# Who sends the distances, how the gates are chained and split, and how the last expert is stored, in a fused attention and mixture-of-experts kernel

## The chip, the cores and the metric

The kernel runs on all 8 cores of one Trainium2 chip. Each core computes 4 of the 32 batches and holds all weights; nothing passes between cores. The metric is the device time in microseconds of the slowest core: 132.36 us, the median of 3 runs (132.27 to 132.59).

## The reference, cut to what matters

`x` and `ctx` are 32 x 128 x 256 in float32. First every batch is aligned by dynamic time warping: a 128 x 128 matrix of distances, a cost recursion over it, a walk back along the cheapest path, and a sum of context rows into the positions of the path. Then come a layer norm and nine experts (one shared, eight routed, the two best of eight per token).

```
xn = layernorm(x)
D = sqrt(max(|ctx|^2 + |xn|^2 - 2 ctx @ xn.T, 0))
R[i, j] = D[i, j] + min(R[i-1, j], R[i, j-1], R[i-1, j-1])
i_idx, j_idx, valid = backtrack(R)              # from the last corner to the first
aligned = zeros.at[j_idx].add(ctx[i_idx] * valid)
x = x + tanh(g_xattn) * aligned
X = layernorm(x)
logits = X @ routing_W.T + expert_bias
act = sqrt(softplus(logits))
combine = act where expert in top_2(act) else 0      # per token
shared = silu(X @ sW1 + sb1) @ sW2 + sb2
routed = sum_e combine[e] * (silu(X @ rW1[e] + rb1[e]) @ rW2[e] + rb2[e])
x = x + tanh(g_ffn) * (shared + routed)
```

## The kernel before

The program is written by hand for each engine: one function per engine, each a fixed list of instructions that wait on semaphores (`wait_ge`) and raise them (`then_inc`). Nothing is reordered, so an instruction also waits for all that stand ahead of it in its list. Partitions hold tokens in the dense parts. `B` is 4, the batches of a core; `NE` is 9, the experts, of which index 0 is the shared one.

1. **Distances.** TensorE makes the products, VectorE and ScalarE turn them into distances; ScalarE's roots (`roots`, line 526) come in three groups, batch 0, batches 1 and 2, and batch 3, and write `Dst`. The recursion wants the two halves of each batch on few partitions, so eight transfers (`send`, line 315) carry `Dst` to `Dall`: 4 issued by SyncE, 3 by GpSimd, 1 by ScalarE. VectorE waits for all eight before its first step.
2. **Recursion** on VectorE, 70 rows (lines 1321 to 1330), with path tables made beside it on TensorE and ScalarE; all engines prepare expert products (`made`) and weights in the gaps. Products are kept as pairs of float16, a high part and a rest; GpSimd makes each rest with the helper `low` (line 405).
3. **Walk**: 63 look-ups one behind the other on VectorE (line 1383). They give for each row the last context position.
4. **Masks and second norm.** TensorE turns the walk's result (`pHigh`, `pLow`), VectorE compares positions with it (lines 1389 to 1396), and TensorE multiplies the masks with context rows and with routing products. VectorE takes statistics (`stats2`, `moments2`), GpSimd the variance with its epsilon (485) and its power -1/2, `rstd2` (487).
5. **Routing.** On VectorE: logits `lg` (1427 to 1434), `mag` (1438), with ScalarE the softplus, `max` over eight columns for the two best, one-hot masks `oh` and `oh2`, the gates. GpSimd takes the square root of the two best values (`root`, 490) beside it.
6. **Split of the gates.** The gates are cut into three bfloat16 parts and laid side by side in `cf` through `cfb` (1484 to 1490); TensorE turns `cf` into `cfT` (1136), from which a small matmul spreads each expert's gates over the partitions (`gate_rows`, 1120).
7. **Experts.** For expert s: `hidden(s)` on TensorE, `normalised(s)` on VectorE (1444), `silu(s)` on ScalarE (795), `gated(s)` on VectorE (1499), `high_halves(s)` on ScalarE (802), `low` on GpSimd, and `second(s)` on TensorE (1107): 12 matmuls, three for each batch, that add into the four outputs `pY`. Outputs of batches 0 and 1 share one PSUM bank, those of 2 and 3 another. `second(0)` is cut in pieces around the transposes of `cf`.
8. **Output.** VectorE adds the residual for two batches at a time (1512), SyncE stores two batches at a time (344).

`raise_clock(n)` is n matmuls whose result nobody reads.

## Time and profile before

| | |
|---|---|
| median of 3 runs | 132.36 us (132.27 to 132.59) |
| profiled execution | 132.03 us, slowest core (6) spans 130.2 us |
| spans of the cores | 128.2 to 130.2 us, granted TensorE clock 0.863 to 0.881 |
| busy on core 6 | PE 99.6 us, PEld 72.2, DVE 104.3, ACT 92.0, POOL 62.3 |
| the chain that ended last, by engine | DVE 49%, PE 32%, DMA 5%, issue 4%, POOL 4%, ACT 3% |
| DMA | 4.45 MB in 6349 packets, 5808 of them on the queue of SyncE |

The span is what one core's instructions cover, from first to last; the time of the execution has about 1.8 us around it. PE is TensorE's matmuls, PEld its weight loads, DVE VectorE, ACT ScalarE, POOL GpSimd, SPq and ACTq the queues of SyncE and ScalarE. Busy shares over the whole span say little here, as each stage has its own limit; the chain says which engine's work ended each wait. "issue" in the chain is time for which the profile shows nothing that was waited for.

### The profile page before, as it was taken

What the parts mean: (1) busy time and instruction counts of PE and PEld (TensorE: products, weight loads), DVE (VectorE), ACT (ScalarE), POOL (GpSimd) and SP (SyncE); (2) the same over time, 40 slices, a digit from 0 to 9 for tenths busy, and PEclk for the clock granted to TensorE, in tenths of its full rate; (3) what the DMA queues carried; (4) which work ended last, traced back from release to release, by engine and by line L of the source; (5) the groups of instructions that cost most, each with busy time, mean ns of one, the idle gap of its engine ahead of it and who ended that gap; (6) DMA issues with size and microseconds to landing.
All of it is one profiled execution on the core that took longest, in us unless ns stands there. A gap on an engine that the chain in (4) does not pass through costs nothing.

```text
span 130.2 us, 2879 instructions; the slowest of 8 cores (128.2 to 130.2 us)
## 1 busy us (share of the span) xinstructions
PE 99.6 (76%) x781; PEld 72.2 (55%) x781; DVE 104.3 (80%) x736; ACT 92.0 (71%) x231; POOL 62.3 (48%) x107
## 2 busy tenths in 40 slices
PE   3999620079985265489939999997898998999980
PEld 3899620077434152446717564354587996686760
DVE  6587596499969999999998999999958599886231
ACT  3455777096379998876787999996776584977400
POOL 7459089012860000000003999999994252585620
PEclk9999985555599955558997799999999999999999
DMA  3889943000000000000000000000000000000004
GB/s 101 194 229 232 293 65 36 4 3 0 3 0 0 0 3 0 0 8 0 0 3 5 0 3 0 0 0 9 2 5 0 0 5 0 0 5 0 0 0 161
DMA packets 6349, 4.45 MB, mean 34 GB/s; under 512 B 1232, under 2 KB 6310, under 8 KB 6334
## 3 DMA queue, kind: packets, MB, share of 16 engines
q1 hardware_dynamic: 5808, 3.97, 11.7%
q10 hardware_dynamic: 334, 0.19, 0.8%
q0 software_dynamic: 192, 0.11, 0.7%
q8 instruction: 6, 0.10, 0.3%
q14 instruction: 9, 0.07, 0.2%
HBM read 3.43 MB, written 0.52 MB: 30 GB/s over the span
## 4 chain that ended last, share of the span: by engine, by line
DVE 49%; PE 32%; DMA 5%; issue 4%; POOL 4%; ACT 3%; DVEq 0%; POOLq 0%
DVE junk L1383 16%; PE bank L1107 9%; DMA Dall<-Dst 5%; PE bank L825 5%; DVE RL L1297 4%; DVE arena L1330 4%; PE bank L932 4%; DVE arena L1321 4%; DVE arena L1327 3%; PE bank L924 3%; DVE run_min L1305 3%; DVE run_min L1283 3%; DVE LF L1288 2%; PE bank L864 2%; ACT Dst L526 2%
## 5 line engine op out<-in xcount | busy, mean ns | idle before, releaser
L1383 DVE SCALAR_TENSOR_TENSOR junk<-bank,VZ,table 128x128 f32<-128x128 f32 x63 | 22.1, 350 | 2.4
L405 POOL TENSOR_TENSOR b2rest<-b,b2part 9x256 f32<-9x256 f32 x1 | 0.7, 657 | 32.1 <-ACT b2part L676 32.1
L1327 DVE TENSOR_TENSOR_SCAN arena<-arena,Dall 128x33 f32<-128x33 f32 x70 | 14.9, 213 | 0.0
L405 POOL TENSOR_TENSOR Dall<-xnT,Dall 128x512 f16<-128x512 f32 x9 | 10.4, 1156 | 8.1 <-ACT Dall L802 6.7
L1321 DVE TENSOR_TENSOR arena<-arena 128x32 f32<-128x32 f32 x70 | 11.9, 170 | 2.9 <-DMA Dall<-Dst 2.8
L609 ACT ACTIVATE run_add<-LF 128x64 f16<-128x64 f16 x35 | 9.1, 261 | 7.1 <-DVE LF L1288 6.9
L1107 PE MATMUL bank<-w,Dall 128*128 128x256 f16 x108 | 13.0, 273 | 0.1
L955 PE MATMUL bank<-RL,spreadM 128*128 128x128 f16 x64 | 10.7, 247 | 2.2 <-DVE RL L1297 2.1
L405 POOL TENSOR_TENSOR made<-xn,made 128x384 f16<-128x384 f32 x13 | 11.7, 909 | 0.1
L1107 PEld LDWEIGHTS bank<-w,Dall 128*128 128x128 f16 x108 | 10.0, 98 | 2.6 <-issue 1.2
L566 ACT CAST made<-bank 128x384 f16<-128x384 f32 x24 | 11.4, 474 | 0.0
L1297 DVE TENSOR_TENSOR_SCAN RL<-run_add,run_min 128x66 f16<-128x66 f16 x35 | 9.8, 279 | 1.2 <-ACT run_add L609 1.1
L956 PE MATMUL bank<-RL,spreadM 128*128 128x128 f16 x64 | 10.7, 248 | 0.0
L618 ACT ACTIVATE table<-bank 128x512 f16<-128x512 f32 (+1 forms) x17 | 9.7, 576 | 1.3 <-PE bank L956 1.3
L825 PE MATMUL bank<-ident,ones 128*128 128x128 f32 x38 | 8.6, 360 | 2.2 <-POOL ones L360 2.2
L1330 DVE STREAM_SHUFFLE arena<-arena 128x1 f32<-128x1 f32 x68 | 9.8, 144 | 0.0
L898 PE MATMUL bank<-w,xTs 128*128 128x384 f16 x24 | 9.3, 387 | 0.3 <-ACT w L571 0.3
L924 PE MATMUL bank<-ident,sq 128*128 128x128 f32 x16 | 3.8, 431 | 7.4 <-ACT sq L545 7.4
L899 PE MATMUL bank<-w,xTs 128*128 128x384 f16 x24 | 9.1, 377 | 0.0
L900 PE MATMUL bank<-w,xTs 128*128 128x384 f16 x24 | 9.0, 376 | 0.0
L955 PEld LDWEIGHTS bank<-RL,spreadM 128*128 128x128 f16 x64 | 6.9, 109 | 3.7 <-DVE RL L1297 3.4
L825 PEld LDWEIGHTS bank<-ident,ones 128*128 128x128 f32 x38 | 7.4, 262 | 2.8 <-POOL ones L360 2.2
(305 smaller groups left out, 331.7 us busy)
## 6 DMA issues: line engine op xcount, KB each, us to landing
w1f<-L_ffn_rW SPq DMA_DIRECT2D x2, 512.0 KB, 7.7
w2f<-L_ffn_rW SPq DMA_DIRECT2D x1, 1024.0 KB
xt<-x SPq DMA_DIRECT2D x4, 128.0 KB, 3.9
out<-sq SPq DMA_DIRECT2D x2, 256.0 KB, 2.3
ct<-ctx SPq DMA_DIRECT2D x3, 128.0 KB, 4.8
Dall<-Dst SPq DMA_DIRECT2D x4, 35.0 KB
ct<-ctx ACTq DMA_DIRECT2D x1, 128.0 KB, 3.3
w1f<-L_ffn_sW SPq DMA_DIRECT2D x1, 128.0 KB, 5.5
```

The source lines that it names most:

```text
L405: return nc.gpsimd.tensor_tensor(o, whole, high, ALU.subtract)
L566: nc.scalar.copy(item_half(n, 0), item_bank(n)).then_inc(high_r, 1)
L618: nc.scalar.activation(table[:, rows, :].rearrange("p i (q w) -> p q i w", q=QB), pTab[g % 3].rearrange("p q (i w) -> p q i w", i=GROUP)[: ...
L825: nc.tensor.matmul(o, ones[:, :], ident[:, :], start=True, stop=True)
L955: nc.tensor.matmul(pTab[g % 3][:, q, :], spreadM[:, 0, q, :], RL[:, rows, 0:W], start=True, stop=False)
L956: mm = nc.tensor.matmul(pTab[g % 3][:, q, :], spreadM[:, 1, q, :], RL[:, rows, 1:W + 1], start=False, stop=True)
L1107: mm = nc.tensor.matmul(pY[k], halves[:, s % 3, a, S * k:S * k + S], w2[:, b, (s - 1) % NE, :], start=(s == 0 and k % 2 == 0 and (a, b) == ...
L1297: nc.vector.tensor_tensor_scan(RL[:, rows, :].rearrange("p t w -> p (t w)"), run_add[:, rows, :].rearrange("p t w -> p (t w)"), run_min[:, ...
L1321: nc.vector.tensor_tensor(M[:, t, 1:W + 1], R[:, t, 1:W + 1], R[:, t, 0:W], ALU.min).then_inc(mrow, 1)
L1327: nc.vector.tensor_tensor_scan(R[:, t + 1, :], M[:, t, :], Dall[:, :, t], BIG, ALU.min, ALU.add).then_inc(costs, 1)
L1330: nc.vector.stream_shuffle(M[:, t + 1, 0:1], R[:, t, W:W + 1], shift[1]).then_inc(mrow, 1)
L1383: nc.vector.scalar_tensor_tensor(out=junk[:, :], in0=far_iota, scalar=VH[:, i + 1:i + 2], in1=table[:, i, :], op0=ALU.is_le, op1=ALU.mult, ...
```

## The change

Six edits in one program:

- The eight sends are dealt out anew: GpSimd sends both halves of batch 0 and the first of batch 1, SyncE the second of batch 1 and batch 2, ScalarE both halves of batch 3.
- VectorE's first comparison waits for a new semaphore `vH`, raised when `pHigh` is done, and no longer for `pLow` too.
- The variances go from GpSimd to VectorE (`variances`). The routing scale is applied before `rstd2`, and the last step of `lg` is cut into four, one a batch, of which two wait for the first half of `rstd2`.
- A subtraction of `oh` from `oh2` goes; the gates are the maximum of both and no longer the sum. The three casts of the split become `tensor_tensor` operations, of which the second no longer waits for the residual `res`.
- On TensorE `raise_clock(2)` goes, and all of `second(0)` for batches 2 and 3 stands behind the transposes of `cf`.
- The last expert runs over the batches in the order 0, 2, 1, 3, its third and fourth batch wait until VectorE has read the output that shares their bank, and each batch is finished by VectorE and stored on its own, by SyncE and ScalarE in turn.

```diff
+        LAST_ORDER = (0, 2, 1, 3)
+
+        def store(eng, n):
+            k = LAST_ORDER[n]
+            eng.wait_ge(o_r, n + 1)
+            eng.dma_start(o_v[:, k, :], ot[:, k, :]).then_inc(o_out, 16)
...
         def _(sync):
-            for b in range(B // 2):
-                for side in range(2):
-                    send(sync, b, side, dall[0])
+            for b, side in ((1, 1), (2, 0), (2, 1)):
+                send(sync, b, side, dall[0])
...
-            for k in range(0, B, 2):
-                sync.wait_ge(o_r, k // 2 + 1)
-                sync.dma_start(o_v[:, k:k + 2, :], ot[:, k:k + 2, :]).then_inc(o_out, 16)
-            sync.wait_ge(o_out, 16 * (B // 2))
+            for n in (0, 2):
+                store(sync, n)
+            sync.wait_ge(o_out, 16 * B)
...
         def _(pool):
-            for b, side in ((2, 0), (2, 1), (3, 0)):
+            for b, side in ((0, 0), (0, 1), (1, 0)):
                 send(pool, b, side, dall[1])
...
-                pool.wait_ge(mv2_r, 2 * h + 2)
-                nc.gpsimd.tensor_scalar(var3[:, two], mv2[:, two, 1], unscale2[:, 0:1], LN_EPS, ALU.mult, ALU.add).then_inc(ve2, 1)
                 pool.wait_ge(ve2, h + 1)
...
         def _(act):
-            send(act, 3, 1, dall[2])
+            for side in range(2):
+                send(act, 3, side, dall[2])
...
+            for n in (1, 3):
+                store(act, n)
...
         def _(pe):
             nc.tensor.matmul(pHigh, VZ[:, HS + 1:3 * HS + 1], ident[:, 0::QUAD], start=False, stop=True,
-                             skip_group_check=True)
+                             skip_group_check=True).then_inc(vH, 1)
...
-                for k in batches:
+                for n, k in enumerate(LAST_ORDER if s == NE - 1 else batches):
+                    if s == NE - 1 and n >= 2:
+                        pe.wait_ge(o_r, n - 1)
...
-            pe.wait_ge(rB_r, 2)
-            raise_clock(2)
...
-            pe.wait_ge(pre_r, 2)
-            second(0, (B // 2,), False)
-            pe.wait_ge(rt, 4)
+            pe.wait_ge(rB_r, 2)
+            pe.wait_ge(rt, 5)
             for k in range(B):
                 mm = nc.tensor.transpose(pC[:, S * k:S * k + S], cf[:, k, :], identb[:, :])
             mm.then_inc(cfT_ps, 1)
-            second(0, range(B // 2 + 1, B), False)
+            pe.wait_ge(pre_r, 2)
+            second(0, range(B // 2, B), False)
...
         def _(dve):
-            dve.wait_ge(vT, 1)
+            dve.wait_ge(vH, 1)
...
+            def variances(h):
+                two = slice(2 * h, 2 * h + 2)
+                dve.wait_ge(mv2_r, 2 * h + 2)
+                dve.wait_ge(prep_c, 4)
+                nc.vector.tensor_scalar(var3[:, two], mv2[:, two, 1], unscale2[:, 0:1], LN_EPS, ALU.mult, ALU.add).then_inc(ve2, 1)
...
-            dve.wait_ge(rs2, 2)
-            nc.vector.tensor_tensor(lgs[:, 1, :, :], lgs[:, 0, :, :], rstd2[:, :].unsqueeze(2).to_broadcast([P, B, E]),
-                                    ALU.mult).then_inc(lg_r, 1)
+            nc.vector.tensor_scalar(lgs[:, 1, :, :], lgs[:, 0, :, :], back[:, 1:2], None, ALU.mult).then_inc(lg_r, 1)
             dve.wait_ge(lg_r, 2)
+            for k in range(B):
+                dve.wait_ge(rs2, k // 2 + 1)
+                nc.vector.scalar_tensor_tensor(out=lg[:, k, :], in0=lgs[:, 1, k, :], scalar=rstd2[:, k:k + 1],
+                                               in1=ebias[:, :], op0=ALU.mult, op1=ALU.add).then_inc(lg_r, 1)
...
-            link(nc.vector.tensor_tensor(oh2[:, :, :], oh2[:, :, :], oh[:, :, :], ALU.subtract))
...
-            nc.vector.tensor_tensor(gate[:, :, :], oh[:, :, :], oh2[:, :, :], ALU.add).then_inc(rt, 1)
+            nc.vector.tensor_tensor(gate[:, :, :], oh[:, :, :], oh2[:, :, :], ALU.max).then_inc(rt, 1)
...
-            nc.vector.tensor_copy(cfb[:, :, 2:5, :], gate[:, :, :].unsqueeze(2).to_broadcast([P, B, 3, E])).then_inc(rt, 1)
+            gates3 = gate[:, :, :].unsqueeze(2).to_broadcast([P, B, 3, E])
+            nc.vector.tensor_tensor(cfb[:, :, 2:5, :], gates3, gates3, ALU.max).then_inc(rt, 1)
             dve.wait_ge(rt, 2)
-            link(nc.vector.tensor_tensor(res[:, :, :], gate[:, :, :], cfb[:, :, 2, :], ALU.subtract))
-            nc.vector.tensor_copy(cfb[:, :, 1:6:4, :], res[:, :, :].unsqueeze(2).to_broadcast([P, B, 2, E])).then_inc(rt, 1)
-            dve.wait_ge(rt, 3)
-            link(nc.vector.tensor_tensor(res[:, :, :], res[:, :, :], cfb[:, :, 1, :], ALU.subtract))
-            nc.vector.tensor_copy(cfb[:, :, 0, :], res[:, :, :]).then_inc(rt, 1)
+            nc.vector.tensor_tensor(res[:, :, :], gate[:, :, :], cfb[:, :, 2, :], ALU.subtract).then_inc(rt, 1)
+            nc.vector.tensor_tensor(cfb[:, :, 1:6:4, :], gate[:, :, :].unsqueeze(2).to_broadcast([P, B, 2, E]),
+                                    cfb[:, :, 2:4, :], ALU.subtract).then_inc(rt, 1)
+            dve.wait_ge(rt, 4)
+            nc.vector.tensor_tensor(cfb[:, :, 0, :], res[:, :, :], cfb[:, :, 1, :], ALU.subtract).then_inc(rt, 1)
...
+            for n, k in enumerate(LAST_ORDER):
+                dve.wait_ge(x1_r, k + 1)
+                dve.wait_ge(y_r, n + 1)
+                nc.vector.scalar_tensor_tensor(out=ot[:, k, :], in0=pY[k], scalar=outg[:, 1:2], in1=xt[:, k, :],
+                                               op0=ALU.mult, op1=ALU.add).then_inc(o_r, 1)
```

VectorE's list from the first statistics of the second norm to `mag`. Before:

```order
L1402 BN_STATS st<-bank 128x6 [waits al] x2
L1406 BN_AGGR mv<-st 128x2 [waits st2_r] x2
L1402 BN_STATS st<-bank 128x6 [waits al] x2
L1406 BN_AGGR mv<-st 128x2 [waits st2_r] x2
L1427 TENSOR_TENSOR lgs<-bank,tokens_lg 128x32 [waits lg_ps]
L1430 TENSOR_TENSOR lgs<-lgs,rstd 128x32 [waits rs2,lg_r]
L1434 SCALAR_TENSOR_TENSOR lg<-lgs,back,ebias 128x32 [waits prep_c,lg_r]
L1438 SCALAR_TENSOR_TENSOR mag<-lg 128x32 [waits lg_r]
```

After:

```order
L1408 BN_STATS st<-bank 128x6 [waits al] x2
L1412 BN_AGGR mv<-st 128x2 [waits st2_r] x2
L1418 TENSOR_SCALAR var<-mv,unscale 128x2 [waits prep_c,mv2_r]
L1408 BN_STATS st<-bank 128x6 [waits al] x2
L1412 BN_AGGR mv<-st 128x2 [waits st2_r] x2
L1418 TENSOR_SCALAR var<-mv,unscale 128x2 [waits prep_c,mv2_r]
L1437 TENSOR_TENSOR lgs<-bank,tokens_lg 128x32 [waits lg_ps]
L1439 TENSOR_SCALAR lgs<-lgs,back 128x32 [waits lg_r]
L1443 SCALAR_TENSOR_TENSOR lg<-lgs,rstd,ebias 128x8 [waits rs2,lg_r]
L1443 SCALAR_TENSOR_TENSOR lg<-lgs,rstd,ebias 128x8 [waits rs2] x3
L1446 SCALAR_TENSOR_TENSOR mag<-lg 128x32 [waits lg_r]
```

The two variances stand behind their aggregates, the second pair of statistics behind the first of them, and the work that needs `rstd2` is cut into four small steps.

VectorE's list from the last mask of the two best (`oh2`, printed as `oh`) to the first product of the gated experts. Before:

```order
L1470 TENSOR_TENSOR oh<-eq,sorted_key 128x32 [waits sort_r]
L1472 TENSOR_TENSOR oh<-oh 128x32 [waits chain]
L1474 SCALAR_TENSOR_TENSOR oh<-oh,hscale,root 128x32 [waits pw,chain]
L1477 SCALAR_TENSOR_TENSOR oh<-oh,hscale,root 128x32
L1480 TENSOR_TENSOR gate<-oh 128x32 [waits chain]
L1444 TENSOR_TENSOR arena<-bank,Dall 128x512 [waits rB_r,h_ps]
L1484 CAST cf<-gate 128x4x24 [waits rt]
L1486 TENSOR_TENSOR res<-gate,cf 128x32 [waits rt]
L1487 CAST cf<-res 128x4x2x8 [waits chain]
L1489 TENSOR_TENSOR res<-res,cf 128x32 [waits rt]
L1490 CAST cf<-res 128x4x8 [waits chain]
```

After (lines have moved by 8 to 14):

```order
L1478 TENSOR_TENSOR oh<-eq,sorted_key 128x32 [waits sort_r]
L1481 SCALAR_TENSOR_TENSOR oh<-oh,hscale,root 128x32 [waits pw,chain]
L1484 SCALAR_TENSOR_TENSOR oh<-oh,hscale,root 128x32
L1487 TENSOR_TENSOR gate<-oh 128x32 [waits chain]
L1452 TENSOR_TENSOR arena<-bank,Dall 128x512 [waits rB_r,h_ps]
L1492 TENSOR_TENSOR cf<-gate 128x4x24 [waits rt]
L1494 TENSOR_TENSOR res<-gate,cf 128x32 [waits rt]
L1495 TENSOR_TENSOR cf<-gate,cf 128x4x2x8
L1498 TENSOR_TENSOR cf<-res,cf 128x4x8 [waits rt]
```

One link is gone ahead of the two products with `root`; the first cast has become a `TENSOR_TENSOR` from the gates, and the part of 4x2x8 no longer follows a wait of its own.

TensorE's list from the end of the last `hidden` ahead of the gates. Before:

```order
L825 MATMUL bank<-ident,ones 128x128 [waits rB_r]
L825 MATMUL bank<-ident,ones 128x128
L1128 MATMUL bank<-ident,gate 128x128 [waits rt,pre_r]
L1128 MATMUL bank<-ident,gate 128x128 x3
L1107 MATMUL bank<-w,Dall 128x256 [waits w2l_r,hl_r,pre_r]
L1107 MATMUL bank<-w,Dall 128x256 x2
L1136 MATMUL bank<-identb,cf 51x128 [waits rt]
L1136 MATMUL bank<-identb,cf 51x128 x3
L1107 MATMUL bank<-w,Dall 128x256 [waits w2l_r,hl_r]
L1107 MATMUL bank<-w,Dall 128x256 x2
L1107 MATMUL bank<-w,Dall 128x256 [waits w2l_r,hl_r,hs_r]
L1107 MATMUL bank<-w,Dall 128x256 x5
```

After:

```order
L1088 MATMUL bank<-mask,made 128x128 x2
L1134 MATMUL bank<-ident,gate 128x128 [waits rt,pre_r]
L1134 MATMUL bank<-ident,gate 128x128 x3
L1141 MATMUL bank<-identb,cf 51x128 [waits rt,rB_r]
L1141 MATMUL bank<-identb,cf 51x128 x3
L1116 MATMUL bank<-w,Dall 128x256 [waits w2l_r,hl_r,pre_r]
L1116 MATMUL bank<-w,Dall 128x256 x5
L1116 MATMUL bank<-w,Dall 128x256 [waits w2l_r,hl_r,hs_r]
L1116 MATMUL bank<-w,Dall 128x256 x5
```

The two filler matmuls are gone, and the three matmuls of `second(0)` ahead of the transposes now stand behind them, in one run with the next three.

## Rows read from the trace of the kernel before

**Rows 1.** The chain in order of time: start us, us, what.

```profile
18.27 6.14 DMA Dall<-Dst
...
24.49 0.20 DVE arena L1321
```

**Rows 2.** Timeline, the sends: start us, us, engine, line, op, out<-in, [idle before].

```profile
13.65 3.41 SPq L315 DMA_DIRECT2D Dall<-Dst  x4
...
15.93 1.13 SPq L315 DMA_DIRECT2D Dall<-Dst  x2
...
16.59 2.44 POOL L315 DMA_DIRECT2D Dall<-Dst  x3 [3.38 <-ACT Dst L526]
...
17.31 0.66 ACTq L315 DMA_DIRECT2D Dall<-Dst  x1
...
20.31 1.35 DVE L1278 SCALAR_TENSOR_TENSOR made<-w1f 128x1152 f32<-128x1152 f32 x1
```

**Rows 3.** GpSimd's three sends to `Dall`, issue to landing.

```profile
DMA to landing us min/median/max: 3.4/4.1/6.1
```

**Rows 4.** The chain at TensorE's matmuls ahead of the mask products.

```profile
96.55 0.23 PE bank L1038 x2
...
98.50 0.11 PE bank L1052
```

**Rows 5.** Timeline, second layer norm to `mag`.

```profile
99.83 0.27 POOL L485 TENSOR_SCALAR var<-mv,unscale 128x2 f32<-128x2 f32 x1 [1.67 <-DVE mv L1406]
...
100.18 0.72 POOL L487 TENSOR_TENSOR rstd<-var,neghalf 128x2 f32<-128x2 f32 x1
...
100.30 0.30 DVE L1406 BATCH_NORM_AGGREGATE mv<-st 128x2 f32<-128x6 f32 x2
...
102.56 0.19 DVE L1438 SCALAR_TENSOR_TENSOR mag<-lg 128x32 f32<-128x32 f32 x1
```

**Rows 6.** Timeline, the routing chain to the gates.

```profile
104.40 1.64 POOL L490 TENSOR_TENSOR root<-sorted_sp,half 128x8 f32<-128x8 f32 x1 [2.45 <-DVE sorted_sp L1457]
...
106.22 0.19 DVE L1472 TENSOR_TENSOR oh<-oh 128x32 f32<-128x32 f32 x1
...
106.45 0.25 DVE L1474 SCALAR_TENSOR_TENSOR oh<-oh,hscale,root 128x32 f32<-128x32 f32 x1
```

**Rows 7.** Timeline, the split of the gates beside GpSimd.

```profile
107.26 1.15 POOL L405 TENSOR_TENSOR Dall<-xnT,Dall 128x512 f16<-128x512 f32 x1 [1.22 <-ACT xnT L808]
...
107.61 0.87 DVE L1484 CAST cf<-gate 128x96 bf16<-128x96 f32 x1
...
109.21 0.19 DVE L1490 CAST cf<-res 128x32 bf16<-128x32 f32 x1
```

**Rows 8.** Timeline in the look-ups, a two-input step beside GpSimd.

```profile
83.04 0.91 POOL L405 TENSOR_TENSOR made<-cT,made 128x384 f16<-128x384 f32 x1
...
83.33 0.64 DVE L1377 TENSOR_TENSOR outg<-gtanh,wback 128x2 f32<-128x2 f32 x1
```

**Rows 9.** ScalarE's DMA queue from 17.9 to 25: packets, MB, share of 16 engines.

```profile
q10 hardware_dynamic: 132, 0.04, 5.9%
```

**Rows 10.** The chain on TensorE behind the split.

```profile
109.45 0.41 PE bank L1136 x4
...
121.16 4.71 PE bank L1107 x42
```

**Rows 11.** Timeline of the end, and the two stores from issue to landing.

```profile
125.96 1.41 DVE L1512 SCALAR_TENSOR_TENSOR sq<-bank,outg,xt 128x512 f32<-128x512 f32 x2 [4.02 <-PE bank L1107]
...
126.74 1.04 SPq L344 DMA_DIRECT2D out<-sq  x2
...
DMA to landing us min/median/max: 2.2/2.3/2.4
```

**Rows 12.** Stretches: busy us of PE, PEld, DVE, ACT, POOL; PEclk, DMA share, GB/s.

```profile
69.80:73.20 3.40, 3.40 (x26) 1.71 (x23) 3.01 (x19) 3.34 (x11) 2.49 (x4) 0.50 0.03 5
...
95.00:131.00 36.00, 30.32 (x314) 24.61 (x312) 21.49 (x68) 19.91 (x35) 16.99 (x20) 1.00 0.05 16
```

More of the change, by code:

```diff
@@ L1507, in _ @@
                     normalised(s + 2)
-            for h in range(B // 2):
-                two = slice(2 * h, 2 * h + 2)
-                dve.wait_ge(x1_r, 2 * h + 2)
-                dve.wait_ge(y_r, 2 * h + 2)
-                nc.vector.scalar_tensor_tensor(out=ot[:, two, :], in0=bank[Y_BANK[h]][:, :].rearrange("p (k d) -> p k d", k=2),
-                                               scalar=outg[:, 1:2], in1=xt[:, two, :], op0=ALU.mult,
-                                               op1=ALU.add).then_inc(o_r, 1)
+            for n, k in enumerate(LAST_ORDER):
[3 more added lines that the diff above has]
+                                               op0=ALU.mult, op1=ALU.add).then_inc(o_r, 1)
 _SHARED = ['g_xattn', 'g_ffn', 'L0_ffn_routing_W', 'L0_ffn_expert_bias', 'L0_ffn_sW1', 'L0_ffn_sb1',
```

32 lines of the change are left out of this document (13 added, 19 removed).

## The prediction

> **What bounds the kernel now.** I read the chain of work that ended last in order of time first, then the timeline at its changes of engine, then the queues. The reader is to see a relay with one runner at a time. VectorE waits for the eight transfers that carry the distances from `Dst` to `Dall`: its first step of the path recursion starts at 24.49 us, released by a transfer that GpSimd issued at 18.27 [rows 1, 2]. From there to the masks the chain is nearly all VectorE (recursion, then 63 table look-ups), and no edit touches that stretch. Behind it come masks, second layer norm, routing chain and split gates, until TensorE starts to turn them at 109.45. From then until 125.87 the chain names TensorE alone [rows 10]: what this stretch waits for decides the rest. Last come two steps on VectorE and two stores [rows 11].
>
> The sum is made against the profiled execution (130.2 us of span on its slowest core, 132.03 us of time, 1.8 us around the span); the median before is 132.36. I carry savings over to the median.
>
> **The eight sends.** In numbers SyncE goes from 4 to 3, GpSimd stays at 3, ScalarE goes from 1 to 2; what changes is who carries which batch. GpSimd now gets batch 0, ready at 13.6 (SyncE's first send is at 13.65), and half of batch 1; its third waits for the roots of batches 1 and 2, so it starts at 16.59, as its first did, and the two behind it, up to 18.27, are gone [rows 2]. A send of GpSimd lands 3.4, 4.1 (median) or 6.1 us after its issue [rows 3]. The last issue is now ScalarE's second, at 17.31 + 0.66 = 17.97. With GpSimd's landing times as bounds, it lands between 21.4 and 24.1, against 24.41 now (18.27 + 6.14). The recursion could start no earlier than 21.66, where VectorE ends its squares of `w1` (20.31 + 1.35) [rows 2]. So the bounds are -0.3 to -2.8 us, if ScalarE's queue is no slower than GpSimd's; the second rival has the other side. No row shows two sends behind each other on ScalarE's queue, so I take the slow end, -0.30, as that row is nearest in load. The second issue delays ScalarE's table load and squares behind it by 0.66; VectorE first needs ScalarE again inside the recursion, behind 24.49, so I cost it at nothing; with that cover gone it would be the 0.66.
>
> **The `vH` semaphore** releases the first comparison two small matmuls earlier. It saves nothing: the chain comes to TensorE's first mask matmul (98.50) out of TensorE's own queue, not out of VectorE [rows 4]; the matmuls of the token parts hide the comparison. Without that cover it would be worth the 0.4 of two matmul pairs like the one at 96.55.
>
> **Variances on VectorE, and the logits.** GpSimd's two variances (0.27 each and about 0.08 of hand-over) leave its queue [rows 5]. On VectorE the first starts at about 99.77, right behind the aggregate, and I give it 0.15 (0.19 is the price of 32 columns [rows 6]); GpSimd's first power starts at 100.02 instead of 100.18. VectorE's statistics of batches 2 and 3 move back by 0.2, so the aggregates that ended at 100.60 end at 100.80, the second variance at 100.98, and the second power runs from 101.08 to 101.80, where it was 101.25 to 101.97 by the same sum. Then only the two halves of the last `lg` step stand between the power and `mag`: from 101.89 on, the second 0.13 behind, with its end at 102.24 (a step with a scalar from memory takes 0.25 for 32 columns [rows 6], 0.22 for 8). `mag` starts at 102.27 instead of 102.56: -0.29. The bounds are 0 (the four small steps cost what the two wide ones did) and -0.45 (they follow as closely as the cheapest tiny ones).
>
> **The chain to the gates.** The removed subtraction is one link of 0.22 (106.22 to 106.45). GpSimd's power `root` must not take its place: it ended at 106.04, now 105.75; the step that waits for it started at 106.45 and would now start at 105.94, so 0.1 of room is left [rows 6]. The gates are ready 0.51 earlier.
>
> **The split of the gates is where I choose.** The cast of the gates took 0.87 us for 96 columns and ended at 108.48, just behind GpSimd's subtraction (107.26 to 108.41) [rows 7]. The casts that follow, with GpSimd idle, fit four links into 0.92 us (108.48 to 109.40). So the cast was held up by GpSimd. The change turns it into a `tensor_tensor` with both inputs in SBUF. Is that form free of it? The timeline has one: at 83.33 `outg`, a `TENSOR_TENSOR` of 2 columns with both inputs in SBUF, took 0.64 us and ended at 83.97, right behind a GpSimd subtraction that ran to 83.95 [rows 8]. So I expect the new form to wait too. The Trainium skill (SBUF — State Buffer, "Who interferes with whom") says that a VectorE instruction with two SBUF inputs contends with a GpSimd instruction that reads SBUF; the two rows agree.
>
> Who is first? GpSimd's subtraction follows the first expert's ScalarE chain, which hangs on `mag` and comes about 0.27 earlier: 106.99 to 108.14. The new copy comes behind the second normalised product, 0.51 earlier: 107.10. GpSimd wins by 0.11. Were it the other way, VectorE's next link would be caught instead, so the order matters little. The copy then ends at 108.21, and instead of four links (0.92) there are about two and a half (residual and second part follow without a wait between them, then the third part): 0.55. The last part is done at 108.76 instead of 109.40: -0.63.
>
> **TensorE's order takes part of it back.** Before, three of the twelve matmuls of `second(0)` ran while TensorE waited for the split. Now all twelve stand behind the transposes. 42 take 4.71 [rows 10], 0.112 each, so three are 0.34 more on the path, and the gain here is 0.63 - 0.34 = 0.29. If the copy is held up less, this price stays. `raise_clock(2)` goes from an idle stretch; at nothing. The rest up to 125.87 is TensorE's own work without gaps, so it only shifts.
>
> **The last expert.** The 42nd of its last 48 matmuls ends at 125.87 [rows 10], 0.112 each, so batch 0, three matmuls earlier, is done at 125.53. VectorE's step has 256 columns instead of 512 (0.74 [rows 11]), about 0.48, next one 0.40 behind: 125.62 to 126.10 for batch 0, to 126.50 for batch 2. TensorE now waits for the reader of the same bank: batch 1 runs 126.17 to 126.70, batch 3 126.57 to 127.10. VectorE ends batch 3 at 127.67 instead of 127.37: +0.30. The last store carries half the bytes: of the 2.2 to 2.4 us from issue to landing [rows 11] I estimate 0.5 less, and 0.06 more for ScalarE's issue. Net -0.14, between +0.3 (the store's time is all latency) and -0.4.
>
> **Sum:** 0.30 + 0.29 + 0.14 = 0.73 us: the profiled time would go from 132.03 to 131.3, and the median from 132.36 to 131.63. I forecast 131.6.
>
> **Rivals.**
> *The split is free of GpSimd.* For it: most two-input steps of VectorE run at their usual length. Against it: the row of `outg`. Then the copy ends at 107.36 and the third part at 107.93; the transposes are bound by TensorE's gate matmuls (107.99 against 109.45), and with the 0.34 that leaves 1.1 instead of 0.29: 130.8.
>
> *The sends come late: slower.* Both hardware queues now get their first send at 15.93 or later, where SyncE had two out from 13.65 [rows 2]. ScalarE's queue took 5.9% of 16 engines over 7.1 us for 132 packets, 51 ns each [rows 9]. How many engines share the rows of one send no row says; it may be few. If four serve them, one send of 128 rows costs 1.63 us; the first of the five lands at 15.93 + 3.4 = 19.3, the last four sends later, 25.8: +1.35 against 24.49 instead of -0.30. The time is 132.36 + 1.35 - 0.43 = 133.3. From a start of the recursion at 25.3 on it decides the sign; 2.3 us (15.93 less 13.65) bounds the loss. Against it: the same five sends existed before. The Trainium skill (DMA: Bandwidth & Descriptors, "Why a DMA increments its semaphore by 16 and not by 1") says that the number of engines is the largest up to 16 that divides the slowest dimension of both sides; here 128 and 4, so four engines, for this reason a real contender.
>
> *GpSimd's queue was the brake.* If ScalarE's second send lands as the median (4.1), at 22.1, the recursion starts 2.3 earlier, of which the preparations of TensorE and ScalarE, which have their own pace, may eat a part; with 1.3 kept the time is 130.6.
>
> *The clock falls.* TensorE's granted clock is full from 95 us on, and half in a stretch of 3.4 us that ends at 73.2 [rows 12]. Such a stretch in the tail would cost 1.7: 133.3. Against it: TensorE now idles less between the gates and the transposes than before.
>
> *Nothing to see.* The sends even out and the tail gives 0.2 to 0.4: 132.1.
>
> **Numbers.** Forecast 0.43; free split 0.08; late sends 0.20; sends much earlier 0.15; clock 0.02; nothing 0.12. Differences under 0.3% (0.4 us) can't be told from no change, so the forecast case itself, centred 0.3 beyond that bound, gives a fifth to "same". Faster: 0.34 + 0.08 + 0.15 = 0.57; same: 0.09 + 0.12 = 0.21; slower: 0.20 + 0.02 = 0.22. The range is 130.3 to 133.1; the likeliest case has 131.1 to 132.1 of its own.
>
> **What would show it.** Right: the recursion starts 0 to 0.6 earlier relative to the roots, and ScalarE's send is the last; the copy of the gates lasts 0.9 to 1.1 us and ends with GpSimd's subtraction; transposes 0.6 earlier; twelve matmuls in one run behind them; gaps on TensorE between the last batches. Wrong: a copy of about 0.25 us; a start of the recursion beyond 25; any half clock behind 95 us.

## The result, and the profile after

The changed kernel took 133.85 us (median of 8 runs, 132.9 to 136.72), the kernel before 132.48 beside it: a ratio of 1.0118, 95% interval 1.0085 to 1.0151. It is 1.2% slower, where 0.6% faster was forecast. In some runs (the one of 136.72 among them) some cores had TensorE at a lower clock through the tail; ratios leave such runs out, and stage lengths behind the recursion's start leave such cores out.

The page of the changed kernel (slowest core, 0): span, granted clock in 40 slices, DMA packets, queues, and the chain's shares by engine.

```profile
span 132.3 us, 2879 instructions; the slowest of 8 cores (130.2 to 132.3 us)
...
PEclk9999965555579755556999599999999999999999
...
DMA packets 6381, 4.45 MB, mean 34 GB/s; under 512 B 1264, under 2 KB 6342, under 8 KB 6366
...
q1 hardware_dynamic: 5420, 3.67, 11.0%
q10 hardware_dynamic: 754, 0.49, 1.8%
...
DVE 46%; PE 32%; DMA 10%; issue 4%; ACT 4%; SPq 2%; POOL 1%; ACTq 1%; DVEq 0%
```

Against the table of before, DMA in the chain has doubled from 5% to 10%, and VectorE's share fell from 49% to 46%. The clock is full from the 24th slice on: the clock rival did not happen. The sends of the same core, from the timeline, with the first step of the recursion:

```profile
14.03 1.66 POOL L315 DMA_DIRECT2D Dall<-Dst  x2 [1.19 <-ACT Dst L530]
...
15.79 2.36 SPq L315 DMA_DIRECT2D Dall<-Dst  x3
15.99 0.96 POOL L315 DMA_DIRECT2D Dall<-Dst  x1 [0.30 <-ACT Dst L530]
...
17.11 1.41 ACTq L315 DMA_DIRECT2D Dall<-Dst  x2
...
26.08 0.19 DVE L1327 TENSOR_TENSOR arena<-arena 128x32 f32<-128x32 f32 x1 [4.58 <-DMA Dall<-Dst]
```

and the two pieces of the chain ahead of that step:

```profile
17.11 0.67 ACTq L315
...
17.82 8.14 DMA Dall<-Dst
```

ScalarE's second send is out of its engine at 17.8, about where I had it, and lands 8.14 us later, where I had allowed 3.4 to 6.1 [rows 3]. VectorE starts at 26.08 instead of 24.49 [rows 1, 2], after 4.58 us of waiting. On the mean core (the mean of the eight) ScalarE's second send lands at 25.98; on core 2 SyncE's last one lands behind it.

Stage by stage, from the same rows on all eight cores (means, us). The start is that of the first scan, 0.23 behind the first step.

| stage | before | after | difference | forecast |
|---|---|---|---|---|
| start of the recursion | 24.24 | 26.41 | +2.17 | -0.30 |
| to the first statistics | 73.39 | 73.28 | -0.11 | 0 |
| to `mag` | 3.81 | 3.60 | -0.21 | -0.29 |
| to the gates | 4.33 | 4.11 | -0.22 | -0.22 |
| to the third part of the split | 2.51 | 2.46 | -0.05 | -0.12 |
| to the end of VectorE's last step | 17.97 | 18.66 | +0.69 | +0.64 |
| to the end | 3.07 | 2.61 | -0.46 | -0.44 |
| span | 129.32 | 131.13 | +1.81 | -0.73 |

All steps but the first come out within 0.11 us of the forecast. The whole miss stands in the first row. (The five other kernels below that deal whole sends in this way start the scan at 26.01 to 26.45.) SyncE's first send is issued at 15.79, where before two were on their way from 13.65 [rows 2]. Between `mag`'s inputs and the tail the trace reads as predicted. Second layer norm to `mag`, core 0 (columns as in [rows 5]):

```profile
101.88 0.23 DVE L1418 TENSOR_SCALAR var<-mv,unscale 128x2 f32<-128x2 f32 x1
...
102.19 0.72 POOL L491 TENSOR_TENSOR rstd<-var,neghalf 128x2 f32<-128x2 f32 x1 [1.92 <-DVE var L1418]
...
103.02 0.23 DVE L1418 TENSOR_SCALAR var<-mv,unscale 128x2 f32<-128x2 f32 x1
...
103.33 0.70 POOL L491 TENSOR_TENSOR rstd<-var,neghalf 128x2 f32<-128x2 f32 x1 [0.41 <-DVE var L1418]
...
103.65 0.77 DVE L1443 SCALAR_TENSOR_TENSOR lg<-lgs,rstd,ebias 128x8 f32<-128x8 f32 x4
...
104.46 0.19 DVE L1446 SCALAR_TENSOR_TENSOR mag<-lg 128x32 f32<-128x32 f32 x1
```

A variance takes 0.23, where I had given 0.15, the powers still 0.7, and between the second power's end (104.03) and `mag` only the last small steps are left. The split:

```profile
108.57 0.19 DVE L1487 TENSOR_TENSOR gate<-oh 128x32 f32<-128x32 f32 x1
...
109.16 1.15 POOL L411 TENSOR_TENSOR Dall<-xnT,Dall 128x512 f16<-128x512 f32 x1 [1.22 <-ACT xnT L813]
109.28 1.15 DVE L1492 TENSOR_TENSOR cf<-gate 128x96 bf16<-128x96 f32 x1
...
110.83 0.20 DVE L1498 TENSOR_TENSOR cf<-res,cf 128x32 bf16<-128x32 f32 x1
...
111.18 0.38 PE L1141 MATMUL bank<-identb,cf 128*51 128x128 bf16 x4 [1.14 <-DVE cf L1498]
...
111.50 1.48 PE L1116 MATMUL bank<-w,Dall 128*128 128x256 f16 x12
```

The copy starts 0.12 behind GpSimd's subtraction, lasts 1.15 and ends 0.12 behind it. The twelve matmuls follow the transposes in one run. The end:

```profile
123.13 4.76 PE L1116 MATMUL bank<-w,Dall 128*128 128x256 f16 x42
...
127.67 0.88 DVE L1518 SCALAR_TENSOR_TENSOR sq<-bank,outg,xt 128x256 f32<-128x256 f32 x2 [3.69 <-PE bank L1116]
128.18 1.51 SPq L323 DMA_DIRECT2D out<-sq  x2
...
128.21 0.90 PE L1116 MATMUL bank<-w,Dall 128*128 128x256 f16 x6 [0.32 <-DVE sq L1518]
128.58 1.52 ACTq L323 DMA_DIRECT2D out<-sq  x2
...
128.82 0.88 DVE L1518 SCALAR_TENSOR_TENSOR sq<-bank,outg,xt 128x256 f32<-128x256 f32 x2 [0.27 <-PE bank L1116]
```

42 matmuls, a wait, then three and three, each group behind VectorE's reading of the bank; VectorE ends at 129.70.

### The profile page after: what moved, and what is told of

It reads as the page before. It is cut to its first block, busy times and chain, and to the rows that moved or that the text cites. A ratio compares the mean times of both kernels' runs of the same rounds, so it can differ in the third digit from the quotient of the medians.

```text
span 132.3 us, 2879 instructions; the slowest of 8 cores (130.2 to 132.3 us)
## 1 busy us (share of the span) xinstructions
PE 100.1 (76%) x777; PEld 71.9 (54%) x777; DVE 106.2 (80%) x741; ACT 92.0 (70%) x231; POOL 61.2 (46%) x105
## 4 chain that ended last, share of the span: by engine, by line
DVE 46%; PE 32%; DMA 10%; issue 4%; ACT 4%; SPq 2%; POOL 1%; ACTq 1%; DVEq 0%
DVE junk L1389 16%; PE bank L1116 9%; DMA Dall<-Dst 6%; PE bank L1088 5%; DVE RL L1303 4%; PE bank L939 4%; DVE arena L1336 4%; DVE arena L1327 4%; DMA xt<-x 3%; DVE arena L1333 3%; PE bank L931 3%; DVE run_min L1311 3%; DVE run_min L1289 3%; ACT Dst L530 2%; DVE LF L1294 2%
## 5 line engine op out<-in xcount | busy, mean ns | idle before, releaser
L962 PE MATMUL bank<-RL,spreadM 128*128 128x128 f16 x64 | 11.1, 253 | 2.2 <-DVE RL L1303 2.1
L963 PE MATMUL bank<-RL,spreadM 128*128 128x128 f16 x64 | 11.1, 254 | 0.0
L832 PE MATMUL bank<-ident,ones 128*128 128x128 f32 x34 | 7.7, 362 | 2.2 <-POOL ones L366 2.2
L905 PE MATMUL bank<-w,cTs 128*128 128x384 f16 x24 | 7.9, 329 | 1.1 <-ACT xn L555 0.7
```

The costliest lines, as they stand in the source:

```text
L905: nc.tensor.matmul(o, lhsT(0, i), rhs(0, i), start=(i == 0), stop=False)
L962: nc.tensor.matmul(pTab[g % 3][:, q, :], spreadM[:, 0, q, :], RL[:, rows, 0:W], start=True, stop=False)
L963: mm = nc.tensor.matmul(pTab[g % 3][:, q, :], spreadM[:, 1, q, :], RL[:, rows, 1:W + 1], start=False, stop=True)
```

## The experiments

**1. The sends alone, both ways.** `old_sends` is the changed kernel with the old dealing:

```diff
-            for b, side in ((1, 1), (2, 0), (2, 1)):
+            for b, side in ((0, 0), (0, 1), (1, 0), (1, 1)):
                 send(sync, b, side, dall[0])
-            for b, side in ((0, 0), (0, 1), (1, 0)):
+            for b, side in ((2, 0), (2, 1), (3, 0)):
                 send(pool, b, side, dall[1])
-            for b, side in ((3, 0), (3, 1)):
+            for b, side in ((3, 1),):
                 send(act, b, side, dall[2])
```

VectorE's counts of landings go with it, here and below.

> The changed kernel with the eight sends dealt as before (SyncE four, GpSimd three, ScalarE one); all else as changed. If the sends alone made the loss: the recursion starts on the mean core at 24.2 us as before (26.4 with the change), and the time is below the kernel before by what the other edits give, 0.25 us by the two traces (31.69 - 31.44 from the first statistics to the end) to 0.43 by my forecast: 131.9 to 132.2. If something else of the change slows the front (the new semaphore, the order of instructions), the start stays beyond 25 and the time near 133.8.

`new_sends_alone` is the kernel before with the new dealing.

> The kernel before with the new dealing of the sends alone. If the sends alone made the loss: the start at 26.4 on the mean core, 2.2 later than before, and a time 1.5 to 2.2 us above the kernel before, 134.0 to 134.7. If the loss needs the other edits: a start at 24.2 to 25 and no more than 0.5 above.

Measured: `old_sends` starts its scan at 24.36 on the mean core, and its time is 1.002 of before (0.998 to 1.006). `new_sends_alone` starts at 26.01 and takes 1.0165 (1.0104 to 1.0225, from three runs); on its core 0:

```profile
26.07 0.19 DVE L1321 TENSOR_TENSOR arena<-arena 128x32 f32<-128x32 f32 x1 [4.20 <-DMA Dall<-Dst]
```

So the sends alone made the loss. The rest of the change gives 0.36 us on the mean core (spans of 129.30 against 129.66 us over the cores of all runs, with standard errors of 0.10 and 0.07), near the 0.43 forecast for it. No gain shows in the time; the time goes by the slowest of eight cores, whose spans scatter by 0.9, which may hide it.

**2. Start, queue or capacity?** Three other dealings of the changed kernel, given by the same three lists: `first_early` and `four_and_four` (four hardware sends instead of five) and `one_queue`.

```diff
-            for b, side in ((1, 1), (2, 0), (2, 1)):                  # SyncE
+            for b, side in ((0, 0), (0, 1), (1, 0)):                  # first_early
+            for b, side in ((0, 0), (0, 1), (3, 0)):                  # four_and_four
+            for b, side in ((1, 1), (2, 0), (2, 1), (3, 0), (3, 1)):  # one_queue
-            for b, side in ((0, 0), (0, 1), (1, 0)):                  # GpSimd, as it is in one_queue
+            for b, side in ((1, 1), (2, 0), (2, 1)):                  # first_early
+            for b, side in ((1, 0), (1, 1), (2, 0), (2, 1)):          # four_and_four
-            for b, side in ((3, 0), (3, 1)):                          # ScalarE, as it is in first_early
+            for b, side in ((3, 1),):                                 # four_and_four; none in one_queue
```

> The changed kernel; SyncE sends both halves of batch 0 (ready at 13.6) and the first of batch 1, GpSimd the second of batch 1 and batch 2, ScalarE both halves of batch 3 as in the change. Five sends stay on the two hardware queues, only two of them start 2 us earlier. Theory A, the five share a few engines and need some 7.5 us together from the first packet (15.2 to 22.3 before, 17.15 to 24.9 changed, on core 0): the last packet at about 23, the recursion starts at 24.2 to 24.6, the time 131.9 to 132.5. Theory B, two sends one behind the other on ScalarE's queue need 8 us in any case: the start stays at 26, the time at 133.6.

> The changed kernel; SyncE sends both halves of batch 0 and the first of batch 3, ScalarE the second of batch 3, GpSimd four: batches 1 and 2. Theory A (a shared capacity of the hardware queues, 1.5 us a send): the hardware queues end one send earlier, at 21 to 22.5; the last is GpSimd's fourth, issued at about 19.3, landing 3.5 to 4.5 later, 22.8 to 23.8; the recursion starts at 23.2 to 24.2, at the best 1 us earlier than before, and the time is 130.9 to 131.9. Theory B (ScalarE's queue alone is slow with two): the same start, since it has one. If GpSimd's fourth send is as slow as its third was before (6.1 us), the start is at 25.4 and the time 133.

> The changed kernel with batch 3 sent by SyncE too, behind its three sends; ScalarE sends nothing, GpSimd as in the change. Five sends on hardware queues as in the change, the first just as late. Theory A (a few engines serve all hardware sends, whichever queue they are in; 7.5 us for five from the first packet): the recursion starts at 25.5 to 26.6 on the mean core, as with the change (26.4). Theory B (ScalarE's queue is what is slow): with that queue empty the start is at 24 to 25.

Measured, means of eight cores. The rows of the hardware sends are the 280-byte packets of the DMA records; GpSimd's queue has its rows in packets of 4200 and 560 bytes, and small ones beside them, of which the last is counted:

| kernel | first hardware row | last | GpSimd's last packet | scan starts | ratio |
|---|---|---|---|---|---|
| before | 15.37 | 22.92 | 22.98 | 24.24 | 1 |
| changed | 17.33 | 25.18 | 20.36 | 26.41 | 1.0118 |
| first_early | 15.47 | 23.16 | 23.19 | 24.69 | 1.0021 (0.9987 to 1.0054) |
| four_and_four | 15.47 | 23.27 | 23.49 | 25.65 | 1.0201 (1.0134 to 1.0269) |
| one_queue | 17.14 | 23.63 | 20.01 | 24.63 | one run, no ratio |

`first_early` moves two sends about 2 us ahead and wins 1.7 us back with two sends still on ScalarE's queue: theory B alone falls. Its core 0:

```profile
13.55 2.81 SPq L315 DMA_DIRECT2D Dall<-Dst  x3
...
17.22 1.26 ACTq L315 DMA_DIRECT2D Dall<-Dst  x2
...
24.74 0.19 DVE L1327 TENSOR_TENSOR arena<-arena 128x32 f32<-128x32 f32 x1 [3.17 <-DMA Dall<-Dst]
```

`one_queue` wins 1.8 back with the same late start: theory A alone falls too, as I had expected 25.5 to 26.6. On core 0 its last send is issued at the same time as in the change and lands 5.89 later instead of 8.14 (chain, then timeline):

```profile
17.85 5.89 DMA Dall<-Dst
```

```profile
23.76 0.19 DVE L1327 TENSOR_TENSOR arena<-arena 128x32 f32<-128x32 f32 x1 [2.93 <-DMA Dall<-Dst]
```

`four_and_four` went by its last sentence: GpSimd's fourth send landed at 25.34, and taking one away from the hardware queues brought nothing. Its ratio rests on three runs; on the mean core it spans 1.0 us more than before.

Neither theory counts GpSimd's transfers, and the same DMA records show them beside the others. From 18 to 19.5 us, while GpSimd's rows pass, the hardware rows pass at 58 to 72 a us in the six kernels with the change's dealing, and at 66 and 69 in the two with a single hardware queue (`one_queue`, and `act_queue` of experiment 4). From 20 to 22 us, with GpSimd's rows through, it is 95 to 117 on two queues, 133 and 138 on one. So the second queue costs its time behind GpSimd's transfers, and these slow the hardware rows on one queue and on two alike, as I read it: no run was without them.

**3. What a send is paid for.** Half the rows, then half the bytes a row:

```diff
-            eng.dma_start(Dall[lane:lane + QB, 1:W + 1, :], Dst[:, b, side, :])
+            eng.dma_start(Dall[lane:lane + QB, 1:W // 2 + 1, :], Dst[0:S // 2, b, side, :])   # half_rows
+            eng.dma_start(Dall[lane:lane + QB, 1:W + 1, 0:T // 2], Dst[:, b, side, 0:T // 2]) # half_bytes
```

> The changed kernel, each send carrying 64 rows of 280 bytes instead of 128 (the rest of the distances is left out; the steps behind it are the same). Theory A, the rows of the sends pass one after the other through a few engines: the 7.8 us that the hardware sends take on core 0 from first to last packet halve to 3.9, and the recursion starts at about 22.3 on the mean core, where VectorE's squares nearly bound it. Theory C, each send pays a fixed time whatever it carries: the start stays at 26.

> The changed kernel, each send carrying 128 rows of 140 bytes (the second half of the time steps is left out). If the number of rows sets the price (theory A as I hold it): the start stays at 26 to 26.4 on the mean core. If it is the bytes: about 22.3, as with half the rows.

Measured: with half the rows the hardware rows pass in 2.7 us (17.52 to 20.21) instead of 7.85, with half the bytes in 4.0 (17.06 to 21.06); the scan starts at 21.98 and 22.53. So it is transport, not a fixed wait per send, and that the number of rows alone sets the price is wrong: as many rows of half the bytes need half the time. But a whole row has no fixed price either, since half as many of them need a third of the time. Both edits also halve what GpSimd sends, so how much of each gain comes from that isn't separated. In `half_rows` the sends are hidden on core 0, VectorE goes from its squares into the recursion without a wait:

```profile
21.19 1.35 DVE L1284 SCALAR_TENSOR_TENSOR made<-w1f 128x1152 f32<-128x1152 f32 x1
...
22.47 0.18 DVE L1327 TENSOR_TENSOR arena<-arena 128x32 f32<-128x32 f32 x1
```

**4. ScalarE's queue by itself.** `act_queue` has all five hardware sends on ScalarE:

```diff
-            for b, side in ((1, 1), (2, 0), (2, 1)):
-                send(sync, b, side, dall[0])
...
-            for b, side in ((3, 0), (3, 1)):
+            for b, side in ((1, 1), (2, 0), (2, 1), (3, 0), (3, 1)):
                 send(act, b, side, dall[2])
```

> The changed kernel with all five hardware sends issued by ScalarE one behind the other (0.67 us each, from 17.1 to 20.4); GpSimd as in the change. If ScalarE's queue is slow in itself, 2.1 to 2.5 us a send: the last row at 28 or later, the recursion starts at 28.5 to 30. If it is the sharing of two queues that costs and one queue does 1.3 us a send: the last row at 24.5 to 25.3, bound by the first row at 18.5 and five sends, and the start at 25.5 to 26.3. ScalarE's squares of the weights come 2 us later and may show in the recursion.

Measured on core 0:

```profile
15.71 0.67 ACTq L315 DMA_DIRECT2D Dall<-Dst  x1
...
16.42 0.56 ACTq L315 DMA_DIRECT2D Dall<-Dst  x1
...
17.02 2.00 ACTq L315 DMA_DIRECT2D Dall<-Dst  x3
...
23.74 0.19 DVE L1327 TENSOR_TENSOR arena<-arena 128x32 f32<-128x32 f32 x1 [2.31 <-DMA Dall<-Dst]
```

The issues came 1.4 us earlier than I had written, since a send waits for its own roots only and ScalarE's sequencer issues it while the later roots are still being computed. The five took from 17.05 to 23.46 on the mean core, 6.4 us, as SyncE's five did alone (6.5), and the scan starts at 24.53. ScalarE's queue is not slow. Sharing costs: five late sends on two queues take 7.5 to 7.85 us in the six kernels that have them, 1.0 to 1.4 us longer than on either queue alone (one execution each).

**5. The split.** `low_waits` keeps GpSimd away from it:

```diff
                 pool.wait_ge(hi2_r, s + 1)
+                if s == 0:
+                    pool.wait_ge(rt, 5)
                 low(halves[:, s % 3, 1, :], hsc[:, s % HSC, :], halves[:, s % 3, 0, :]).then_inc(hl_r, 1)
```

> The changed kernel; GpSimd's first subtraction of the expert loop waits for the last part of the split (rt 5), so that GpSimd is idle while VectorE splits the gates. If that subtraction is what holds the first copy up (1.15 us, ending 0.12 behind it): the copy lasts 0.25, as a tensor_tensor of 96 columns alone, and the third part is done 0.9 us earlier behind the gates (1.56 instead of 2.46 on the mean core). TensorE then has to wait for the subtraction, which ends 1.2 us behind the third part, so the last matmul comes only 0.1 to 0.2 earlier. If the copy is long in itself (96 columns through a broadcast): 1.15 as before, and the last matmul comes 1.2 later.

On core 1:

```profile
107.89 0.19 DVE L1489 TENSOR_TENSOR gate<-oh 128x32 f32<-128x32 f32 x1
...
108.60 0.25 DVE L1494 TENSOR_TENSOR cf<-gate 128x96 bf16<-128x96 f32 x1
...
109.25 0.20 DVE L1500 TENSOR_TENSOR cf<-res,cf 128x32 bf16<-128x32 f32 x1
...
109.63 1.16 POOL L411 TENSOR_TENSOR Dall<-xnT,Dall 128x512 f16<-128x512 f32 x1 [2.38 <-DVE cf L1500]
```

The copy lasts 0.25 and the third part is done 1.57 behind the gates: GpSimd is what holds it. TensorE gains nothing, where 0.1 to 0.2 was expected, as it now waits for the subtraction: from the gates to its last matmul 20.59 us, 20.53 with the change.

**6. TensorE's order.** `piece_back` puts three matmuls ahead of the transposes again:

```diff
+            pe.wait_ge(pre_r, 2)
+            second(0, (B // 2,), False)
             pe.wait_ge(rt, 5)
             for k in range(B):
                 mm = nc.tensor.transpose(pC[:, S * k:S * k + S], cf[:, k, :], identb[:, :])
             mm.then_inc(cfT_ps, 1)
-            pe.wait_ge(pre_r, 2)
-            second(0, range(B // 2, B), False)
+            second(0, range(B // 2 + 1, B), False)
```

> The changed kernel with the first three matmuls of the shared expert's second product (batch 2) ahead of the transposes again. My forecast's step: they fit between the gate matmuls and the transposes (109.9 to 111.2 on core 0, with GpSimd's part ready at 110.3), the transposes start no later, and TensorE's last matmul comes 0.34 us earlier: from the end of the third part of the split to the last matmul 17.73 instead of 18.07 on the mean core. Rival: they delay the transposes, since they become ready only 0.7 us ahead of them: 0 to 0.2 gained.

On core 0:

```profile
107.75 0.49 PE L1116 MATMUL bank<-w,Dall 128*128 128x256 f16 x3 [0.53 <-POOL Dall L411]
...
108.27 0.41 PE L1143 MATMUL bank<-identb,cf 128*51 128x128 bf16 x4
...
108.61 1.16 PE L1116 MATMUL bank<-w,Dall 128*128 128x256 f16 x9
```

The transposes start no later (0.06 behind the third part), nine matmuls follow instead of twelve, and from the third part to VectorE's last step it is 18.26 instead of 18.66 us: 0.40 gained. Some of that is not the three matmuls: with the change the transposes start 0.15 behind the third part, 0.09 later than here.

**7. The end.** `old_tail` has the last expert as before; `split_first_pair_tail` has VectorE's steps as before but a store for each batch, and the split ahead of the second normalised product, with GpSimd's wait of `low_waits`.

```diff
-        LAST_ORDER = (0, 2, 1, 3)
+        LAST_ORDER = (0, 1, 2, 3)          # split_first_pair_tail
-            eng.wait_ge(o_r, n + 1)
+            eng.wait_ge(o_r, n // 2 + 1)   # split_first_pair_tail
-                    if s == NE - 1 and n >= 2:
-                        pe.wait_ge(o_r, n - 1)
...
-            normalised(1)                  # moved behind the split in split_first_pair_tail
...
-            for n, k in enumerate(LAST_ORDER):
+            for h in range(B // 2):        # both: the old step of two batches
```

> The changed kernel with the last expert as before: batches in order, two at a time on VectorE, two stores on SyncE. My forecast's term for this edit is -0.14 us (VectorE's last step +0.30, store -0.5, ScalarE's issue +0.06). From the end of the split's third part to the end of the span the changed kernel has 21.27 us on the mean core: this one would have 21.41; to VectorE's last step 18.35 instead of 18.66, and 3.07 behind it instead of 2.61. If separate stores gain nothing here (pair_tail's took 3.34 behind the last step): 21.0.

> The changed kernel with the wait of low_waits, and the split put ahead of the second normalised product; and with the last expert in the order 0, 1, 2, 3 again without waits between batches, VectorE adding two batches at a time (as before) but each batch stored on its own by SyncE and ScalarE. Split: the copy 0.25, the third part 0.95 us behind the gates instead of 2.46, the subtraction of GpSimd over 0.4 to 0.6 earlier than with the change; the start of the second product 0.4 to 0.6 earlier, if the second normalised product and what hangs on it have that much to spare; if not, it is eaten by gaps on TensorE before the second expert. Tail: TensorE ends 0.6 earlier, VectorE 0.3 earlier, the stores as short as with the change: from VectorE's last step to the end 2.6 as changed, 3.1 as before.

`old_tail`: from the third part to VectorE's last step 18.38 us, behind it 2.75 (four cores), so 21.13 in all; the nine kernels with the new end and the change's order on TensorE have 20.91 to 21.27. So the edit alone lies between 0.2 us of gain and 0.1 of loss. For `split_first_pair_tail`, core 2:

```profile
126.05 1.41 DVE L1520 SCALAR_TENSOR_TENSOR sq<-bank,outg,xt 128x512 f32<-128x512 f32 x2 [4.02 <-PE bank L1116]
126.83 1.01 SPq L323 DMA_DIRECT2D out<-sq  x2
126.83 1.04 ACTq L323 DMA_DIRECT2D out<-sq  x2
```

The two stores of a pair are now issued together, and the end comes 3.34 us behind VectorE's last step: more than with two whole stores (2.75 to 3.07) or staggered halves (2.25 to 2.61). Here halving a store paid only where no other half was issued with it; this rests on one execution, of eight cores. Its split had the copy at 0.26 and the third part 1.09 behind the gates, and TensorE began the second product 0.4 us earlier.

**8. Towards a better version.** `mixed_sends` uses both findings, with no send on ScalarE. Then the same once more, run more often (`mixed_timed`), with the split first as in `split_first_pair_tail`, and with the piece back.

```diff
-            for b, side in ((1, 1), (2, 0), (2, 1)):
+            for b, side in ((0, 1), (2, 0), (2, 1), (3, 0), (3, 1)):
                 send(sync, b, side, dall[0])
-            for b, side in ((0, 0), (0, 1), (1, 0)):
+            for b, side in ((0, 0), (1, 0), (1, 1)):
                 send(pool, b, side, dall[1])
```

> The changed kernel; GpSimd sends (0,0), (1,0), (1,1), SyncE (0,1), then batches 2 and 3, ScalarE nothing. The runs so far: from the first hardware row to the last 7.5 to 7.7 us on two queues wherever they start, 6.5 on one; GpSimd's three sends 4.6 us of rows, landing 1.6 behind. Expected: first row at 15.4, the last of SyncE at 22.0 to 22.6 (17.3 and four sends of 1.3), landing at 22.8 to 23.3; GpSimd's third issued at 16.9, landing at 21.5 to 22.5; the recursion starts at 23.0 to 23.6 on the mean core, 0.6 to 1.2 earlier than before. If queue sharing is not what costs (theory A alone, 7.6 us from the first row): 23.9 to 24.2.

On core 0:

```profile
13.43 4.74 SPq L315 DMA_DIRECT2D Dall<-Dst  x5
...
14.03 0.97 POOL L315 DMA_DIRECT2D Dall<-Dst  x1 [1.02 <-ACT Dst L530]
...
16.00 1.61 POOL L315 DMA_DIRECT2D Dall<-Dst  x2 [1.00 <-ACT Dst L530]
...
23.57 0.19 DVE L1327 TENSOR_TENSOR arena<-arena 128x32 f32<-128x32 f32 x1 [2.10 <-DMA Dall<-Dst]
```

> The changed kernel with the sends of mixed_sends and the split ahead of the second normalised product with GpSimd's first subtraction behind it; the end as changed. Sends: the recursion starts at 23.4 on the mean core, 0.83 earlier than before. Split: the second product starts 0.4 earlier than with the change. With the 0.25 to 0.43 of the other edits the mean core spans 1.5 us less than before, and the time is 130.7 to 131.3 against 132.4, a ratio of 0.987 to 0.992. If what the cores gain is taken back by the slowest of eight, as with old_sends (mean core -0.36, time +0.002 of it): 0.995.

> mixed_sends once more, timed. If the late sends are the whole cause of the loss and the rest of the change gives its 0.25 to 0.43 us: the recursion starts 0.8 us earlier than before, the mean core spans 1.0 to 1.2 us less than before, and the ratio is 0.990 to 0.994. If the slowest of eight takes part of it back, as with old_sends: 0.995 to 0.998.

> mixed_sends, and three matmuls of the shared expert's second product ahead of the transposes again. piece_back gave 0.40 us from the split's third part to VectorE's last step (18.26 against 18.66). Mean core 0.4 less than mixed_timed, 1.4 to 1.6 less than before, ratio 0.987 to 0.991; with the same loss at the slowest core 0.992 to 0.995.

Measured: `mixed_sends` took 131.06 us in its one run against 131.56, the scan starting at 23.41 on the mean core, 3.0 earlier than with the change and 0.8 earlier than before, as expected. The three later kernels with the same dealing start it at 23.89, 24.00 and 24.09, so the gain on the kernel before is 0.2 to 0.8 us, and `mixed_timed` missed its 0.8. The times themselves decide nothing: `mixed_and_split_first` has one run that counts against one (131.72 and 131.85 us), `mixed_timed` one (131.92) and `mixed_and_piece_back` two (131.75 in the median), these last two with none of before. The spans of the cores that count can be compared within each comparison: 128.81 for `mixed_timed` and 128.75 with the piece back against 129.95 for before; 128.15 with the split first against 129.30 (standard errors 0.12 to 0.18). That is 1.1 to 1.2 us less for each version. The piece's 0.4 shows in its stage (18.26 us) and not in these spans, and no gain from the split first shows in them either. That any of these is faster in the metric is not shown.

## Why the prediction was wrong

- **The step that failed is the landing of ScalarE's second send.** I gave it GpSimd's times from issue to landing, 3.4 to 6.1 us, and took the slow end as the nearest row. It took 8.14. Those rows were of another issuer, in a program whose hardware queues had begun two microseconds before and had a single send on ScalarE's. The sign of the term was wrong with it: +2.17 us on the mean core for -0.30.
- **The rival had it.** "The sends come late" put the last landing at 25.8 and the time at 133.3; the last landing on ScalarE's queue is at 25.98 on the mean core, and the time 133.85. I gave it 0.20 because the same five sends existed before. That argument counted the sends and not when they start: the first hardware row moved from 15.37 to 17.33 and the last from 22.92 to 25.18, by 2.0 and 2.3. But the rival's reason was half of it: `one_queue` and `act_queue` start their rows as late and begin the scan at 24.63 and 24.53, only 0.3 to 0.4 behind the kernel before. The late start costs its 2 us together with the second queue. That the landing which the rival worked out came so close is luck in part: it gave each send 1.63 us through four engines, where five sends take 1.3 each when alone on a queue, and sharing adds the rest.
- **Four engines.** The page of before has 334 packets on ScalarE's queue:

```profile
q10 hardware_dynamic: 334, 0.19, 0.8%
```

  The page of after has 754, 420 more: one send of 132 [rows 9] and two stores of 144. A send of 128 rows has 4 packets beside its rows, a store of 128 rows has 16. By the Trainium skill (DMA: Bandwidth & Descriptors, "Why a DMA increments its semaphore by 16 and not by 1") each engine that takes part ends with a semaphore write of its own, so these are 4 engines and 16; the trace agrees in the count. That the queues contend in these four is my reading, and not shown; a send spread over 16 engines was not tried.
- **`vH`**: nothing seen, as forecast; the recursion's start to the first statistics moved by 0.11, within its scatter (72.9 to 73.9 over all kernels). It was not tried by itself.
- **Variances and logits**: -0.21 for -0.29. The mis-sized term is the variance on VectorE, 0.23 each instead of 0.15: the second power starts 2.47 us behind the first statistics, where 2.33 was worked out and before it was 2.50.
- **Chain to the gates**: -0.22, as forecast.
- **Split**: the copy waits for GpSimd as forecast (0.25 without it, experiment 5), ending 0.12 behind. From `mag` on, what the third part gained is -0.27 for -0.34. The Trainium skill (SBUF — State Buffer, "Who interferes with whom") has it that a VectorE instruction with two SBUF inputs contends with a GpSimd instruction that reads SBUF. By that rule the copy is held up; 1.15 against 0.25 agrees.
- **TensorE's order**: +0.40 (experiment 6) for +0.34; the later start of the transposes was not in the sum.
- **Last expert**: VectorE's last step +0.28 for +0.30, behind it -0.46 for -0.44. The second agreement is luck in its last digit: between executions what stands behind the last step lies anywhere from 2.75 to 3.07 with the old end and from 2.25 to 2.61 with the new.
- The range, 130.3 to 133.1, missed because it stopped short even of the rival's own time, 133.3, to which I had given 0.20, and of its outer bound, a loss of 2.3 us (15.93 less 13.65). I had worked both out and carried neither into it.

## What to carry to other kernels

When transfers are dealt to other queues, price the whole train, from its first start and by the queues that it runs on, and not the last issue alone. Here two queues and a late start began the scan at 26.0 to 26.5, two queues and an early start at 24.7 (24.2 in the kernel before, with a single send on the second queue), one queue and a late start at 24.5 to 24.6, one queue and an early start at 23.4 to 24.1: each by itself cost little, both together 2 us. So keep such a train on one queue and start it with the first data ready. A bound taken from another issuer's transfers is no bound; where a rival's arithmetic fits the packet counts, its price belongs in the range.

## What the runs showed of the hardware

- Five late sends on two hardware queues need 7.5 to 7.85 us where either queue alone needs 6.4 to 6.5, all with GpSimd's three beside them. Why is not settled.
- While GpSimd's rows passed (18 to 19.5 us), the hardware rows of these kernels passed at 58 to 72 a us; behind them (20 to 22 us) at 95 to 117 on two queues and 133 to 138 on one.
- Rows of 140 bytes passed about twice as fast as as many of 280 (4.0 against 7.85 us), though each is one packet; with half as many rows of 280 bytes it was 2.7 us. GpSimd's transfers were halved in both.
- Two half stores issued at once by SyncE and ScalarE landed later (3.34 us behind VectorE's last step, one execution) than the same bytes in one store (2.75 to 3.07).
